# Context attention: two heads per step, from different partition quarters

### What is the reference?

```python
def _L2_xattn_ref(q, k, v):
    N_HEAD = 8
    b, d, m = q.shape          # 16, 128, 256
    c = v.shape[1]             # 128
    h = N_HEAD
    qh = q.reshape(b * h, d // h, m)      # 128 heads of 16 x 256
    kh = k.reshape(b * h, d // h, -1)
    vh = v.reshape(b * h, c // h, -1)
    scale = 1.0 / jnp.sqrt(jnp.asarray(d // h, dtype=q.dtype))
    qk = jnp.einsum('bdm,bdn->bmn', qh, kh) * scale     # 256 x 256, contraction over 16
    sm = jax.nn.softmax(qk, axis=-1)
    ret = jnp.einsum('bmn,bcn->bcm', sm, vh)            # 16 x 256 per head
    return ret.reshape(b, c, m)
...
x = _layernorm(x + _L2_xattn_ref(x, ctx_2048, ctx_2048), axis=-1)
```

### What does the change do?

Heads are taken in pairs (0,2), (1,3), (4,6), (5,7), whose rows lie in different partition quarters. A step v handles the units 2v and 2v+1: the four score matmuls are issued alternating between the two heads, and so are the four weighing matmuls. Scores have four banks, the exponentials six buffers, the transposed weights four. TensorE's program order is scores of pair v, transposes of pair v-1, weighing of pair v-2. VectorE's is the two maxima of pair v, then the two normalisations of pair v-1. The scores, maxima and exponentials of the next group's first pair are issued ahead of the group's tail, and the last group is written out apart from the loop of the three others.

```diff
     nc, tail = c.nc, c.tail
     H, ROWS, QUAD = 8, 16, 32
     U = GB * H
-    SCORES = (0, 1, 4)
+    PAIRS = ((0, 2), (1, 3), (4, 6), (5, 7))
+    V = GB * len(PAIRS)
+    SCORES = (0, 1, 4, 5)
...
-    p, pT = room.take(3, DC, D), room.take(2, DC, D)
-    neg, tot = room.take(3, DC), room.take(3, DC)
+    p, pT = room.take(6, DC, D), room.take(4, DC, D)
+    neg, tot = room.take(6, DC), room.take(6, DC)
...
+
+    def unit(u):
+        return u // H, PAIRS[u // 2 % len(PAIRS)][u % 2]
+
...
-            pe.wait_ge(s["zeroed"], 1)
-            with pe.Fori(0, NG) as g:
-                def scores(u):
-                    i, h = u // H, u % H
-                    rows = slice(h // 2 * QUAD, (h // 2 + 1) * QUAD)
-                    if h == 0:
-                        pe.wait_ge(s["masked"], g * GB + i + 1)
-                    pe.wait_ge(s["p_ready"], g * U + u + 1)
-                    c.alone(pe)
-                    for m in range(DC):
-                        last = nc.tensor.matmul(c.bank[SCORES[u % 3]][:, m * D:(m + 1) * D],
+            def scores(g, v):
+                if v % len(PAIRS) == 0:
+                    pe.wait_ge(s["masked"], g * GB + v // len(PAIRS) + 1)
+                pe.wait_ge(s["p_ready"], g * U + 2 * v + 2)
+                c.alone(pe)
+                for m in range(DC):
+                    for u in (2 * v, 2 * v + 1):
+                        i, h = unit(u)
+                        rows = slice(h // 2 * QUAD, (h // 2 + 1) * QUAD)
+                        last = nc.tensor.matmul(c.bank[SCORES[u % 4]][:, m * D:(m + 1) * D],
                                                 xm[rows, h % 2, i, m * P:(m + 1) * P],
-                                                cg[rows, i, :],
-                                                start=True, stop=True)
-                    last.then_inc(s["sc_ps"], 1)
-
-                def turn(u):
+                                                cg[rows, i, :], start=True, stop=True)
+                        if m == DC - 1:
+                            last.then_inc(s["sc_ps"], 1)
+
+            def turn(g, v):
+                for u in (2 * v, 2 * v + 1):
                     pe.wait_ge(s["pt_copied"], g * U + u + 1)
                     pe.wait_ge(s["pn_ready"], g * U + u + 1)
+                    c.alone(pe)
                     for m in range(DC):
                         for n in range(DC):
                             last = nc.tensor.transpose(c.bank[2 + u % 2][:, n * D + m * P:n * D + (m + 1) * P],
-                                                       p[:, u % 3, m, n * P:(n + 1) * P], c.ident[:, :])
+                                                       p[:, u % 6, m, n * P:(n + 1) * P], c.ident[:, :])
                     last.then_inc(s["pt_ps"], 1)
 
...
-                def weigh(u):
-                    i, h = u // H, u % H
-                    lo = h // 2 * QUAD
-                    pe.wait_ge(s["pt_copied"], g * U + u + 3)
-                    c.alone(pe)
-                    for n in range(DC):
+            def weigh(g, v):
+                pe.wait_ge(s["pt_copied"], g * U + 2 * v + 4)
+                c.alone(pe)
+                for n in range(DC):
+                    for u in (2 * v, 2 * v + 1):
+                        i, h = unit(u)
+                        lo = h // 2 * QUAD
                         last = nc.tensor.matmul(tail.y_bank(i)[lo:lo + QUAD, :],
-                                                cm[:, h % 2, n, i * P + lo:i * P + lo + QUAD], pT[:, u % 2, n, :],
+                                                cm[:, h % 2, n, i * P + lo:i * P + lo + QUAD], pT[:, u % 4, n, :],
                                                 start=False, stop=h % 2 == 1 and n == DC - 1,
                                                 skip_group_check=True)
-                    last.then_inc(s["y_ps"], 1)
-
-                for u in range(U + 3):
-                    if u < U:
-                        scores(u)
-                    if 2 <= u < U + 2:
-                        turn(u - 2)
-                    if u == 2:
+                last.then_inc(s["y_ps"], 2)
+
+            def group(g, ahead):
+                for v in range(V + 2):
+                    if 0 < v < V:
+                        scores(g, v)
+                    if 1 <= v <= V:
+                        turn(g, v - 1)
+                    if v == 1:
                         tail.pe_may_write(pe, g + n0)
+                        c.alone(pe)
                         for q in range(2):
                             nc.tensor.matmul(c.bank[6 + q][:, :], c.ones[0:1, :], zeros[0:1, :], start=True,
                                              stop=False, skip_group_check=True)
-                    if u >= 3:
-                        weigh(u - 3)
+                    if v >= 2:
+                        weigh(g, v - 2)
                 pe.wait_ge(s["y_ps"], g * U + U)
                 pe.sem_inc(tail.y_ready, 1)
+                if ahead is not None:
+                    scores(ahead, 0)
                 tail.pe(pe, g + n0)
+
+            pe.wait_ge(s["zeroed"], 1)
+            scores(0, 0)
+            with pe.Fori(0, NG - 1) as g:
+                group(g, g + 1)
+            group(NG - 1, None)
...
         def _(act):
-            act.sem_inc(s["p_ready"], 3)
+            def softmax(g, u):
+                act.wait_ge(s["neg_ready"], g * U + u + 1)
+                if u >= 6:
+                    act.wait_ge(s["pt_ps"], g * U + u - 5)
+                c.alone(act)
+                for m in range(DC):
+                    last = nc.scalar.activation(p[:, u % 6, m, :],
+                                                c.bank[SCORES[u % 4]][:, m * D:(m + 1) * D],
+                                                ACT.Exp, bias=neg[:, u % 6, m:m + 1],
+                                                accum_out=tot[:, u % 6, m:m + 1])
+                last.then_inc(s["p_ready"], 1)
+
+            def copy_turned(g, u):
+                act.wait_ge(s["pt_ps"], g * U + u + 1)
+                if u >= 4:
+                    act.wait_ge(s["y_ps"], g * U + (u - 4) // 2 * 2 + 2)
+                c.alone(act)
+                nc.scalar.activation(pT[:, u % 4, :, :].rearrange("p n m -> p (n m)"),
+                                     c.bank[2 + u % 2][:, :], ACT.Copy).then_inc(s["pt_copied"], 1)
+
+            def group(g, ahead):
+                for v in range(V + 1):
+                    for u in (2 * v, 2 * v + 1):
+                        if 0 < v < V:
+                            softmax(g, u)
+                        if v >= 1:
+                            copy_turned(g, u - 2)
+                if ahead is not None:
+                    softmax(ahead, 0)
+                    softmax(ahead, 1)
+                tail.act(act, g, g + n0)
+
+            act.sem_inc(s["p_ready"], 4)
             act.sem_inc(s["pt_copied"], 2)
-            with act.Fori(0, NG) as g:
-                for u in range(U + 2):
-                    if u < U:
-                        act.wait_ge(s["neg_ready"], g * U + u + 1)
-                        if u >= 3:
-                            act.wait_ge(s["pt_ps"], g * U + u - 2)
-                        for m in range(DC):
-                            last = nc.scalar.activation(p[:, u % 3, m, :],
-                                                        c.bank[SCORES[u % 3]][:, m * D:(m + 1) * D],
-                                                        ACT.Exp, bias=neg[:, u % 3, m:m + 1],
-                                                        accum_out=tot[:, u % 3, m:m + 1])
-                        last.then_inc(s["p_ready"], 1)
-                    if u >= 2:
-                        act.wait_ge(s["pt_ps"], g * U + u - 1)
-                        if u >= 4:
-                            act.wait_ge(s["y_ps"], g * U + u - 3)
-                        nc.scalar.activation(pT[:, u % 2, :, :].rearrange("p n m -> p (n m)"),
-                                             c.bank[2 + u % 2][:, :], ACT.Copy).then_inc(s["pt_copied"], 1)
-                tail.act(act, g, g + n0)
+            softmax(0, 0)
+            softmax(0, 1)
+            with act.Fori(0, NG - 1) as g:
+                group(g, g + 1)
+            group(NG - 1, None)
...
+            def biggest(g, u):
+                dve.wait_ge(s["sc_ps"], g * U + u + 1)
+                nc.vector.tensor_reduce(neg[:, u % 6, :],
+                                        c.bank[SCORES[u % 4]][:, :].rearrange("p (m n) -> p m n", m=DC),
+                                        AX_X, ALU.max, negate=True).then_inc(s["neg_ready"], 1)
+
+            def normalise(g, u):
+                pu, tu = p[:, u % 6, :, :], tot[:, u % 6, :]
+                dve.wait_ge(s["p_ready"], g * U + u + 5)
+                c.alone(dve)
+                link.after(nc.vector.reciprocal(tu, tu))
+                nc.vector.tensor_tensor(pu, pu, tu.unsqueeze(2).to_broadcast([P, DC, D]), ALU.mult)\
+                    .then_inc(s["pn_ready"], 1)
+
```

(57 more changed lines are left out.)

### What does the profiler show before the change?

How to read it: one execution, slowest core, us unless ns; L and a number is a source line. 1 busy time by engine, 2 the same in 40 slices (tenths; PEclk the granted TensorE clock), 3 DMA queues, 4 the chain that set the end, 5 groups by cost and what they waited for, 6 DMA issues and landing times. The chain is left out here.

```text
span 5158.4 us, 49943 instructions
## 1 busy us (share of the span) xinstructions
PE 4164.0 (81%) x15158; PEld 2489.6 (48%) x15158; DVE 2759.9 (54%) x5807; ACT 1565.1 (30%) x3930; POOL 217.2 (4%) x254
## 2 busy tenths in 40 slices
PE   6751966656989989899699765999788888799998
PEld 4431522224656656566455433455454445455555
DVE  4458168887767767777523376455324432332222
ACT  3321122325545545455211122454223321111111
POOL 0000000000000000000100000000000000200000
PEclk8775877778999999999899877798888887799999
DMA  1000010000000000000100000000000020000000
GB/s 47 0 17 7 0 66 0 0 33 1 1 1 1 1 1 1 1 1 33 37 0 0 17 0 18 1 0 0 10 13 0 0 86 0 0 0 0 0 0 17
DMA packets 9734, 53.19 MB, mean 10 GB/s; under 512 B 4165, under 2 KB 4566, under 8 KB 7130
## 3 DMA queue, kind: packets, MB, share of 16 engines
q1 hardware_dynamic: 9418, 48.97, 2.5%
q10 hardware_dynamic: 144, 2.10, 0.1%
HBM read 48.97 MB, written 2.10 MB: 10 GB/s over the span
## 5 line engine op out<-in xcount | busy, mean ns | idle before, releaser
L458 PE MATMUL bank<-x_cols,arena 128*128 (+1 forms) x1600 | 725.1, 597 | 28.4 <-ACT x_cols L252 12.5
L526 DVE TENSOR_TENSOR arena<-arena,bank 128x512 f32<-128x512 f32 x176 | 121.2, 689 | 673.0 <-PE bank L474 645.8
L458 PEld LDWEIGHTS bank<-x_cols,arena 128*128 128x128 f32 x1600 | 304.1, 191 | 339.2 <-issue 314.3
L497 ACT ACTIVATE arena<-bank 128x512 f32<-128x512 f32 x200 | 119.5, 597 | 956.1 <-PE bank L462 844.5
L2643 PE MATMUL bank<-arena 128*128 128x512 f32 x768 | 367.5, 601 | 50.9 <-DVE arena L2944 29.0
L474 PE MATMUL bank<-arena 128*128 128x256 f32 x1600 | 375.5, 379 | 0.0
L474 PEld LDWEIGHTS bank<-arena 128*128 128x128 f32 x1600 | 302.8, 190 | 100.3 <-issue 63.2
L1128 PE MATMUL bank<-arena,ident 128*128 128x512 f32 x256 | 167.6, 789 | 138.6 <-DVE arena L1278 138.6
L2653 PE MATMUL bank<-arena 128*128 128x512 f32 x384 | 211.0, 632 | 80.0 <-ACT arena L2804 69.5
L2712 PE MATMUL bank<-arena,xs 128*128 128x256 f32 x1024 | 261.0, 400 | 9.0 <-DVE xs L2914 8.9
L2712 PEld LDWEIGHTS bank<-arena,xs 128*128 128x128 f32 x1024 | 205.6, 202 | 99.8 <-issue 59.1
(11 more groups left out here) (420 smaller groups left out, 7499.6 us busy)
## 6 DMA issues: line engine op xcount, KB each, us to landing
arena<-in_L1x_wproj SPq DMA_DIRECT2D x1, 4096.0 KB, 13.3
arena<-in_L_wg SPq DMA_DIRECT2D x1, 3584.0 KB
arena<-in_L_wu SPq DMA_DIRECT2D x1, 3584.0 KB
arena<-in_L_wd SPq DMA_DIRECT2D x1, 3584.0 KB
arena<-in_L_w SPq DMA_DIRECT2D x3, 768.0 KB
arena<-in_ctx ACTq DMA_DIRECT2D x1, 2048.0 KB, 13.8
x_rows<-in_x SPq DMA_DIRECT2D x1, 2048.0 KB, 13.6
arena<-in_L_ffn_proj SPq DMA_DIRECT2D x2, 1024.0 KB
```

Source lines behind the costliest of these rows:

```text
L458: last = nc.tensor.matmul(c.bank[bank + j % 2][:, :], weight[:, k, lo:lo + P], c.xT[:, k, bass.ds(g * GT, GT)], start=k == 0, stop=k == DC ...
L497: nc.scalar.activation(a[:, j % 2, :], c.bank[j % 2][:, :], activation)\
L526: link.after(nc.vector.tensor_tensor(au[:, j % 2, :], a[:, j % 2, :], c.bank[2 + j % 2][:, :], ALU.mult))
```

### How long did it take before?

| what | value |
|---|---|
| measured time | 5158.12 us |
| profiled execution, span | 5158.4 us |
| TensorE matmul busy in the span | 4164.0 us (81%) |
| VectorE busy / ScalarE busy | 2759.9 us (54%) / 1565.1 us (30%) |
| score matmul instructions of this sublayer (line 2385) | 512, from 3222.2 to 3629.2 us; 372 / 374 / 791 ns (least, median, most) |
| weighing matmul instructions (line 2406) | 512, 145.3 us busy |
| transposes (line 2396) | 512, 91.7 us busy |
| maxima (line 2491) / normalising products (line 2485) | 88.5 us / 88.6 us busy, 128 each |
| 3222 to 3320 us, the first group: TensorE / VectorE / ScalarE busy | 95.47 / 52.63 / 48.34 us, granted clock 0.85 |

### What happened to the run time?

The edit cost 1.1% of the run time.

The changed kernel took 5216.97 us (median of four runs, 5198.27 to 5219.42) against 5153.64 us before in the same series. The ratio is 1.0114, 95% interval 1.0093 to 1.0136: slower, by some 60 us.

The account below looks back on a forecast made before the run. TensorE bounds the sublayer before the change. Fifteen 6.3 us steps (95), 17 filling, drain and tail, 5 slow clock: 117 us per group, 11 above 105.3, 45 over four; perhaps 20 or more for clock; 5220 us, range 5170 to 5310.

Parts of the forecast that it names:

- One chain per pair: In each pair's step, scores, VectorE, transposes and weighing follow one another: 7.3 us without overlap, 6.1 with it, against 5.26 before.
- Step of about 6.3 us: One pair's step in the changed sublayer, a third or so of scores and weighing overlapped; fifteen make 95 us per group.
- overlap take a third of the matmul time: Matmuls in different quarters were assumed to save a third or so of the 4.1 us of scores and weighing per pair.
- A slow clock as an addition of "20 us or more": If the slow clock seen after the tail's pause returns inside the steps, another 20 us or more go.
- Filling, drain and tail of 17 us per group, and 5 for a slow clock: Per group, beside the fifteen steps: 17 us, including about 1.4 of tail delay by maxima, and some 5 for slow clock.
- The other side, 5140 us with nearly full overlap and a step of 5.3 us: Weighing 0.95 and scores 0.85 us, earlier start saving about 4 us per group; chance of any faster result 0.05.

### Why was the prediction right?

The forecast was 5220 us, slower, between 5170 and 5310; the kernel took 5216.97. The main cause is VectorE's new order. It takes both maxima of pair v ahead of the normalisation of pair v-1, and the transposes of pair v-1 stand ahead of everything else on TensorE. So scores, maxima, normalisation, transposes and weighing follow one another without overlap, TensorE waits 2.2 us in each pair's step, and much of the work behind that wait runs at 1.2 GHz: 6.85 us for two units against 5.26. With these two blocks of VectorE swapped, and nothing else, the changed kernel took 5061.17 us, 156 us less; with a like order put into the kernel before it took 5565.62 us, 412 us more than it did.

The direction and the chain were right. That 5220 came within 3 us was luck: the sum had the chain at full clock about 36 us too dear (a step of 6.3 us where 5.70 was measured with the clock kept up, in 60 steps), and the clock about as much too cheap (5 us a group and 20 more, so 40, where 77 were measured). With TensorE kept busy in its wait by added transposes, and the chain left as it was, the kernel took 5140.28 us, 13 us less than before the change: what made the change slower than the kernel before was the slow clock behind the wait, not the wait alone. (The kernel before has some slow clock of its own at the starts of its groups, 0.82 to 0.91 granted over a group.)

Point by point:

- **One chain per pair.** Right. The trace shows each part starting where the last one ended, and a TensorE gap ahead of the transposes in 60 places, 2.23 us on average.
- **Step of about 6.3 us.** Too short by 0.5 us: it measured 6.82 to 6.89 in steady work. Two terms were off, in opposite directions. I let overlap take a third of the matmul time; it takes half. Eight score matmuls took 1.13 us and eight weighing matmuls 0.99 us at full clock, as long as four before. And I left TensorE at full clock in the sum. The transposes of both units took 1.87 us, where the sum had 0.59 for the second unit's behind 0.8 for VectorE's second normalisation, and weighing 1.62 us in place of 1.3.
- **A slow clock as an addition of "20 us or more".** Right in kind, too small. With TensorE idle a third of the steady time, the granted clock was 0.74, against 1.00 before, and transposes ran at 1.2 GHz. With twelve more transposes per pair filling the gap the clock was 1.00, the step 5.70 us and the time 5140.28 us: 77 us of the changed kernel's time were clock, 69 of them in the steps (1.15 us each).
- **Filling, drain and tail of 17 us per group, and 5 for a slow clock.** Together they measured 17.0: the second and third groups took 119.5 us each, less fifteen steps of 6.83. The 5 us that were not needed here made up for most of the short steps (8 us a group), since 117 us per group had been forecast.
- **The other side, 5140 us with nearly full overlap and a step of 5.3 us.** The overlap was full and the step was not 5.3. Even at full clock it was 5.70: the stretch in which TensorE waits for VectorE, 2.2 us, is not shortened by faster matmuls. That the kernel with added transposes took just 5140.28 us does not bear this reckoning out, for its step was 0.4 us longer than the reckoning had it.

The gain that the overlap should bring is real but was lost twice. It went into a wait for VectorE, and then the wait slowed what was left on TensorE. With pairs of heads of one quarter, where nothing overlaps, the kernel took 5269.44 us, so full overlap was worth only 52 us in this order. With the two blocks of VectorE swapped, the step was 4.20 us and bound by ScalarE's exponentials and VectorE.

The order costs 156 us in the changed kernel and 412 us in the kernel before. In the changed kernel 77 of the 156 us came back with the clock alone; the other 79 are the waiting itself. The traces point to the granted clock as one reason, 0.74 and 0.50 over 50 us of steady work: in the latter all of TensorE's work in these 50 us ran at 1.2 GHz. The other is that the chain is there paid once per unit and not once per pair.

The group boundary was not tried by itself, and what it gives or takes stays open. The remainders in the traces don't tell: beside fifteen steps the changed kernel's groups leave 17.0 us, beside 32 units the second to fourth groups before leave 20.7, 16.4 and 25.1, and these numbers hold different amounts of slow clock. But it is not the cause of the loss, since the kernel with the two blocks of VectorE swapped keeps it and is 92 us faster than the kernel before.

### What carries over to other kernels?

When units are grouped for the sake of one engine, look at what the other in-order engines do first in a step. Whatever feeds the earliest consumer must stand ahead of whatever waits for this step's producer; with that order wrong, a part of what faster matmuls save goes into the wait (here TensorE's gap was 1.8 us a step without overlap and 2.2 with it). And an idle gap on TensorE is paid twice, since the work behind it may run at half clock: compare the pace of like instructions before and behind the gap, and the granted clock of the stretch, before blaming the instructions.

### What did the runs show of the hardware?

- Matmuls of 32 rows, or of 32 output columns, in two different partition quarters ran two at a time at no measurable cost: eight score matmuls took 1.13 us where four took 1.13, also when the two output regions of weighing lay in one PSUM bank (0.99 us for eight). The Trainium skill, page "TensorEngine Tiling (Array Packing)", section "Tiling Modes", says that different tiles can load weights and multiply in parallel; these traces agree, with eight weight loads in 0.73 us where four took 0.72.
- Alternation in program order was not needed. With four matmuls of one head and then four of the other the eight scores took 1.14 us, and the kernel 5210.68 us. One head's four need 1.05 us from their start to the next work at full clock, so the second head's matmuls must have run beside them and not behind them. The ends of matmuls are modelled in the profile, but starts say the same: from the start of eight weighing matmuls to that of the scores behind them it was 1.63 us, mostly at 1.2 GHz, where four need 0.98 at full clock. The Trainium skill, page "TensorE: Matmul & The Clock Gate", section "The mechanism", has matmuls start strictly in program order and only weight loads pulled ahead; by that rule the second head's four could overlap with the first's last one at most. This trace does not agree with it. At which stage the order is loosened stays open.
- The clock switched between its two levels within a step of 6.85 us, again and again: 1.2 GHz behind a gap of 2.2 us (granted 0.50 over the transposes), 2.4 GHz by the end of weighing (1.00 over the scores). In the kernel before with its normalisation one unit later, a gap of 1.67 us per unit of 6.61 us and no overlap, it was at 1.2 GHz for 50 us on end (0.50). In the changed kernel with twelve added transposes per pair, gaps of 0.76 and 0.17 us in 5.70, it stayed at 2.4 for as long (1.00).
- Transposes slowed less than twofold at half clock: four of them took 1.01 us from their start to the next work at a granted clock of 0.50, against 0.59 at 1.00, while four score matmuls took 2.0 against 1.05.
